# Projection in 64x64 tiles with three accumulation banks, one bank for scores, and key products one unit later

## The diff under test

A projection's 128 features are split: a matmul of the lower 64 features of quad q is issued beside one of the upper 64 features of quad q-1, which accumulates onto what the lower one left, behind a semaphore of its own. The projection rotates through three banks, and the scores keep one. Within a unit the order on TensorE is now: first projection, keys of the unit two before, second projection, spread weights (of the unit eight before), scores, which wait for the relu unit by unit. VectorE takes the quads one later and the maximum of the scores in the unit behind the scoring.

```diff
-DELAY = 7
+DELAY = 8
+HIST_BANKS = 3
...
-        hist_ps = psum("hist_ps", [128, 2, 512])
+        hist_ps = psum("hist_ps", [128, HIST_BANKS, 512])
...
-        score_ps = psum("score_ps", [128, 2, 512])
+        score_ps = psum("score_ps", [128, 512])
...
-                wait(pe, masked_summed, 2 * (g - 1))
-                for h in range(2):
-                    product = pe.matmul(hist_ps[64 * h:64 * h + 64, g % 2, 0:QCOLS], param("wi"),
-                                        history[:, slot, h, 2 * at:2 * at + 2, :].rearrange("f p s -> f (p s)"),
-                                        start=True, stop=True)
-                product.then_inc(hist_ready, 1)
+            def project(q):
+                if q < QUADS:
...
+                    wait(pe, masked_summed, 2 * (q - HIST_BANKS + 1))
+                    for h in range(2):
+                        product = half_product(q, h, 0)
+                    product.then_inc(lower_done, 1)
+                if q > 0:
+                    pe.wait_ge(lower_done, q)
+                    for h in range(2):
+                        product = half_product(q - 1, h, 1)
+                    product.then_inc(hist_ready, 1)
+
+            def half_product(q, h, upper):
+                unit, at = divmod(q, 2)
+                rows = slice(64 * upper, 64 * upper + 64)
+                return pe.matmul(hist_ps[64 * h:64 * h + 64, q % HIST_BANKS, 0:QCOLS], param("wi", rows),
+                                 history[rows, unit % LOAD_SLOTS, h, 2 * at:2 * at + 2, :].rearrange("f p s -> f (p s)"),
+                                 start=not upper, stop=bool(upper))
...
             def score(j):
-                pe.wait_ge(relu_done, UNIT_PAIRS * end)
-                wait(pe, max_ready, j - 1)
+                wait(pe, max_ready, j)
                 for k in range(end - start):
+                    pe.wait_ge(relu_done, UNIT_PAIRS * (start + k + 1))
...
             for unit in range(UNITS):
                 project(2 * unit)
...
+                if unit >= 2:
+                    keys(unit - 2)
                 project(2 * unit + 1)
...
+                if unit >= DELAY:
+                    spread_attn(unit - DELAY)
                 if unit in SCORED_IN:
                     score(SCORED_IN[unit])
-                if unit >= DELAY:
-                    spread_attn(unit - DELAY)
-                if unit >= 1:
-                    keys(unit - 1)
+            project(QUADS)
+            keys(UNITS - 2)
             score(LAST - 1)
             keys(UNITS - 1)
...
             for unit in range(UNITS):
+                if unit - 1 in SCORED_IN:
+                    maximum(SCORED_IN[unit - 1])
+                if unit > 0:
+                    masked_sum(2 * unit - 1)
                 masked_sum(2 * unit)
-                masked_sum(2 * unit + 1)
-                if unit in SCORED_IN:
-                    maximum(SCORED_IN[unit])
-                if unit >= DELAY:
-                    attended_sum(unit - DELAY, (0, 1, 2))
-                if unit in SCORED_IN:
-                    invert(SCORED_IN[unit])
-                if unit >= DELAY:
-                    attended_sum(unit - DELAY, (3,))
+                if unit - 1 in SCORED_IN:
+                    invert(SCORED_IN[unit - 1])
+                if unit >= DELAY:
+                    attended_sum(unit - DELAY)
```

More of the change, by code:

```diff
@@ L123, in build @@
         result = sb("result", [1, 2, HALF])
-        hist_ps = psum("hist_ps", [128, 2, 512])
+        hist_ps = psum("hist_ps", [128, HIST_BANKS, 512])
         key_ps = psum("key_ps", [128, 2, 512])
-        score_ps = psum("score_ps", [128, 2, 512])
+        score_ps = psum("score_ps", [128, 512])
         attn_ps = psum("attn_ps", [128, 2, 512])
         w1 = param("w1").rearrange("p (c n) -> p c n", c=3)
-        z1 = hist_ps[:, :, 0:HALF]
-        z2, z3, z4 = (score_ps[0:n, j % 2, :].rearrange("p (h n) -> p h n", h=2)
-                      for n, j in ((HID2, LAST - 1), (HID3, LAST - 1), (1, LAST)))
+        z1 = hist_ps[:, 0:2, 0:HALF]
+        z2, z3, z4 = (bank.rearrange("p (h n) -> p h n", h=2)
+                      for bank in (hist_ps[0:HID2, 2, :], hist_ps[0:HID3, 2, :], score_ps[0:1, :]))
         def superblock(unit):
@@ L143, in key_banks @@
         def key_banks(unit):
-            return hist_ps if unit == UNITS - 1 else key_ps
+            return hist_ps[:, 0:2, :] if unit == UNITS - 1 else key_ps
         warmup_cleared = sem("warmup_cleared")
@@ L166, in build @@
         cand_ready = sem("cand_ready")
+        lower_done = sem("lower_done")
         hist_ready = sem("hist_ready")
@@ L357, in _ @@
             act.wait_ge(cand_product, 1)
-            act.activation(cand[:, :], score_ps[:, 0, 0:HALF], ACT.Identity, bias=param("bi")).then_inc(cand_ready, 1)
+            act.activation(cand[:, :], score_ps[:, 0:HALF], ACT.Identity, bias=param("bi")).then_inc(cand_ready, 1)
             act.wait_ge(query_ready, 1)
@@ L379, in _, with keep_busy @@
         def _(pe):
-            def keep_busy(bank=1):
-                pe.matmul(score_ps[:, bank, 0:QCOLS], warmup[:, 0:128], warmup[:, :], start=True, stop=True)
+            def keep_busy():
+                pe.matmul(key_ps[:, 1, 0:QCOLS], warmup[:, 0:128], warmup[:, :], start=True, stop=True)
             def queries():
@@ L396, in queries @@
                 for h in range(2):
-                    product = pe.matmul(score_ps[64 * h:64 * h + 64, 0, 0:HALF], param("wi"),
+                    product = pe.matmul(score_ps[64 * h:64 * h + 64, 0:HALF], param("wi"),
                                         candT[:, h, :, :].rearrange("f g v -> f (g v)"), start=True, stop=True)
                 product.then_inc(cand_product, 1)
[L401 to L407, removed]
-                wait(pe, masked_summed, 2 * (g - 1))
-                for h in range(2):
-                    product = pe.matmul(hist_ps[64 * h:64 * h + 64, g % 2, 0:QCOLS], param("wi"),
-                                        history[:, slot, h, 2 * at:2 * at + 2, :].rearrange("f p s -> f (p s)"),
-                                        start=True, stop=True)
-                product.then_inc(hist_ready, 1)
+            def project(q):
+                if q < QUADS:
+                    unit, at = divmod(q, 2)
+                    if q == 0:
+                        pe.wait_ge(first_quad_landed, 16)
+                    elif at == 0 or q == 1:
+                        pe.wait_ge(batch_landed[unit % LOAD_SLOTS], 16 * (unit // LOAD_SLOTS + 1))
+                    wait(pe, masked_summed, 2 * (q - HIST_BANKS + 1))
[8 more added lines that the diff above has]
+            def half_product(q, h, upper):
+                unit, at = divmod(q, 2)
+                rows = slice(64 * upper, 64 * upper + 64)
+                return pe.matmul(hist_ps[64 * h:64 * h + 64, q % HIST_BANKS, 0:QCOLS], param("wi", rows),
+                                 history[rows, unit % LOAD_SLOTS, h, 2 * at:2 * at + 2, :].rearrange("f p s -> f (p s)"),
+                                 start=not upper, stop=bool(upper))
             def keys(unit):
@@ L431, in score @@
                 start, end = SB_START[j], SB_START[j + 1]
-                pe.wait_ge(relu_done, UNIT_PAIRS * end)
-                wait(pe, max_ready, j - 1)
+                wait(pe, max_ready, j)
                 for k in range(end - start):
+                    pe.wait_ge(relu_done, UNIT_PAIRS * (start + k + 1))
                     for c in range(4):
                         quad = (2 * (start + k) + c // 2) % HID_SLOTS
-                        product = pe.matmul(score_ps[32 * c:32 * c + 32, j % 2, 0:SEQ], wv_rows[:, c % 2, k, :],
+                        product = pe.matmul(score_ps[32 * c:32 * c + 32, 0:SEQ], wv_rows[:, c % 2, k, :],
                                             hidden[:, quad, c % 2, :], start=(k == 0), stop=(start + k == end - 1))
@@ L484, in mlp_stage @@
                     pe.wait_ge(x1_ready, n + 1)
-                    pe.wait_ge(max_ready, LAST)
+                    pe.wait_ge(masked_summed, 2 * QUADS)
                     pe.matmul(z2[:, :, pairs], param("w2"), x1[:, :, pairs], start=True, stop=True).then_inc(z2_ready, 1)
@@ L514, in _ @@
                     queries()
+                if unit >= DELAY:
+                    if unit == DELAY:
+                        pe.wait_ge(spread_made, 1)
+                    spread_attn(unit - DELAY)
                 if unit in SCORED_IN:
@@ L518, in _ @@
                         pe.wait_ge(cand_ready, 1)
+                        pe.wait_ge(query_ready, 1)
                     score(SCORED_IN[unit])
-                if unit >= DELAY:
-                    if unit == DELAY:
-                        pe.wait_ge(spread_made, 1)
-                        pe.wait_ge(query_ready, 1)
-                    spread_attn(unit - DELAY)
-                if unit >= 1:
-                    keys(unit - 1)
             first = UNITS - DELAY
+            project(QUADS)
```

(18 more changed lines are left out.)

## The program it belongs to

```python
cand = candidate_features @ Wi + bi                     # 512 x 64
hist = history_features @ Wi + bi                       # 512 x 200 x 64
hidden = relu((cand @ Wq)[:, None, :] + hist @ Wk)      # 512 x 200 x 64
scores = hidden @ Wv
mask = arange(200)[None, :] < history_length[:, None]
attn = softmax(where(mask, scores, -1e9), axis=1)
interest = einsum('bs,bse->be', attn, hist)
avg = sum(hist * mask[:, :, None], axis=1) / history_length[:, None]
x = concatenate([interest, cand, avg], axis=1)
# three layers: matmul, bias, batch norm, relu (128, 64, 32 wide)
return sigmoid(x @ Wo + bo)[:, 0]
```

## The kernel as it stood

| quantity | before |
|---|---|
| time, median of 3 runs | 210.33 us (209.76 to 211.14) |
| profiled execution, span | 207.3 us |
| TensorE matmul busy | 199.0 us (96%) |
| VectorE busy | 175.0 us (84%) |
| ScalarE busy | 105.7 us (51%) |
| chain that ended last, PE | 94% |
| of that chain: projection, keys, scores, spread weights | 46%, 22%, 12%, 8% |
| masked sum on VectorE (line 558), 256 times | 416 ns mean, 92.7 us |
| weighted sum on VectorE (line 571), 244 times | 358 ns mean, 75.2 us |
| mean DMA rate over the span | 259 GB/s |

### One profiled run, no edit

How to read it: one execution, slowest core, us unless ns; L and a number is a source line. 1 busy time by engine, 2 the same in 40 slices (tenths; PEclk the granted TensorE clock), 3 DMA queues, 4 the chain that set the end, 5 groups by cost and what they waited for, 6 DMA issues and landing times.

```text
span 207.3 us, 6381 instructions
## 1 busy us (share of the span) xinstructions
PE 199.0 (96%) x2124; PEld 76.1 (37%) x2124; DVE 175.0 (84%) x1083; ACT 105.7 (51%) x304; POOL 69.1 (33%) x124
## 2 busy tenths in 40 slices
PE   7999999999999999999999999999999999999763
PEld 3422333343433434343434334333434334343431
DVE  1458588989899898989899898989898998999970
ACT  2245355535465455555365553555454654546733
POOL 7910331816060422406060513315060604224710
PEclk9999999999999999999999999999999999999996
DMA  6999999797969798897979797987969795000000
GB/s 178 412 426 410 414 421 408 261 352 237 323 228 332 246 313 293 260 348 236 317 255 328 219 335 256 309 315 245 340 227 322 234 345 209 0 2 3 3 0 0
DMA packets 10225, 53.72 MB, mean 259 GB/s; under 512 B 1105, under 2 KB 2001, under 8 KB 10194
## 3 DMA queue, kind: packets, MB, share of 16 engines
q1 hardware_dynamic: 9906, 52.95, 71.6%
q10 hardware_dynamic: 288, 0.37, 0.6%
HBM read 53.32 MB, written 0.00 MB: 257 GB/s over the span
## 4 chain that ended last, share of the span: by engine, by line
PE 94%; ACT 2%; DVE 2%; issue 1%; ACTq 0%; DVEq 0%
PE hist_ps L411 46%; PE key_ps L426 22%; PE score_ps L438 12%; PE attn_ps L456 8%; PE score_ps L381 2%; ACT hidden L319 1%; DVE scratch L571 1%; PE hist_ps L469 1%; PE score_ps L487 1%; PE score_ps L495 1%; ACT x L335 1%; PE hist_ps L480 1%; ACT result L347 0%; DVE kept L558 0%; PE key_ps L456 0%
## 5 line engine op out<-in xcount | busy, mean ns | idle before, releaser
L319 ACT ACTIVATE hidden<-key_ps,query 128x200 f32<-128x200 f32 x252 | 87.1, 428 | 54.0 <-PE key_ps L426 53.8
L558 DVE SCALAR_TENSOR_TENSOR kept<-item,lens,hist_ps 128x200 f32<-128x200 f32 x256 | 92.7, 416 | 9.7 <-PE hist_ps L411 9.7
L411 PE MATMUL hist_ps<-history,params 128*64 128x400 f32 x512 | 100.3, 512 | 0.1
L571 DVE CUSTOM_DVE_ANT_0 scratch<-attn_ps,kept 128x200 f32<-128x200 f32 x244 | 75.2, 358 | 0.2 <-PE attn_ps L456 0.2
L426 PE MATMUL key_ps<-kept,params 64*64 64x400 f32 x504 | 54.8, 506 | 0.5 <-DVE kept L558 0.2
L411 PEld LDWEIGHTS hist_ps<-history,params 128*64 128x64 f32 x512 | 31.0, 136 | 64.4 <-issue 62.5
L264 POOL TENSOR_SCALAR attn<-weights,inv_sum 128x200 f32<-128x200 f32 x17 | 7.4, 435 | 121.3 <-DVE inv_sum L586 121.3
L438 PE MATMUL score_ps<-hidden,wv_rows 128*32 128x200 f32 x512 | 25.2, 336 | 1.3 <-ACT hidden L319 1.2
L327 ACT ACTIVATE weights<-scores,neg_max 128x200 f32<-128x200 f32 x17 | 7.9, 462 | 33.0 <-DVE neg_max L580 33.0
L456 PE MATMUL attn_ps<-parts,spread 64*64 64x200 bf16 x488 | 22.3, 258 | 0.0
L438 PEld LDWEIGHTS score_ps<-hidden,wv_rows 128*32 128x32 f32 x512 | 15.0, 109 | 16.1 <-ACT hidden L319 11.1
(11 more groups left out here) (67 smaller groups left out, 55.8 us busy)
## 6 DMA issues: line engine op xcount, KB each, us to landing
history<-history_dram SPq DMA_DIRECT2D x63, 800.0 KB, 5.2
history<-history_dram SPq DMA_DIRECT2D x2, 400.0 KB, 4.7
candT<-candidates_dram SPq DMA_DIRECT2D x1, 256.0 KB, 5.5
params<-parameters_dram SPq DMA_DIRECT2D x1, 248.5 KB, 12.4
params<-parameters_dram ACTq DMA_DIRECT2D x1, 226.5 KB, 2.6
lens_raw<-lengths_dram ACTq DMA_DIRECT2D x1, 136.5 KB, 3.7
probability<-result SPq DMA_DIRECT2D x1, 2.0 KB
```

What stands on the lines that cost most here:

```text
L319: act.activation(hidden[:, g % HID_SLOTS, v, :], banks[:, v, at * SEQ:(at + 1) * SEQ], ACT.Relu, bias=query[:, 2 * g + v:2 * g + v + 1]).t ...
L411: product = pe.matmul(hist_ps[64 * h:64 * h + 64, g % 2, 0:QCOLS], param("wi"), history[:, slot, h, 2 * at:2 * at + 2, :].rearrange("f p s ...
L558: dve.scalar_tensor_tensor(out=kept[:, g % KEPT_SLOTS, u, :], in0=item[:, :], scalar=pair_len[:, col:col + 1], in1=hist_ps[:, g % 2, u * S ...
L571: dve.tensor_tensor_reduce(scratch[:, at, v, :], banks[:, at, v * SEQ:(v + 1) * SEQ], kept[:, q % KEPT_SLOTS, v, :], 1.0, 0.0, ALU.mult, A ...
```

## Measured

New time over old: 1.020, so slower.

The changed kernel takes 214.99 us where the kernel before took 210.23 us beside it: a ratio of 1.020, 95% interval 1.016 to 1.025. That is slower by 1.6 to 2.5%, where 202.8 us was forecast. The profiled execution's span went from 207.3 to 213.0 us.

A forecast was written before the change was run, and what follows sets the result against it. The prediction took TensorE as the limit before and VectorE (2.66 us a unit) after: 2.71 us a unit with waits, 0.15 us less over some 55 units, 8 us, against about 0.5 us for the delay; 202.8 us, range 198.5 to 208.5.

The forecast's parts named there:

- That TensorE alone holds a unit, with VectorE next at 2.66 us: Loop: TensorE never rests in 2.86 us units; relieved to 2.60 us, it leaves VectorE's unchanged 2.66 us as the limit.
- the seams: TensorE between jobs in the loop: 0.3 us per unit without scores, streaming 2.2 us of 2.51, put down to tile-shape changes.
- That VectorE had 0.15 us of room in every unit: Loop: VectorE works 2.66 us of each 2.86 us unit, so units can shrink 0.15 us to 2.71 us with small waits.
- That a change of tile shape costs TensorE 0.15 us: TensorE in the loop: each shape change costs 0.15 us; 1.75 fewer per unit save 0.26 us.
- That the longer delay costs 0.5 us: Behind the loop: delay of eight adds one unit's four weighted sums, at most 0.36 us each, about 0.5 us net.
- The way to the other side: TensorE: seams are loads, now doubled for the projection, and upper halves wait; 0.06 us more per unit, 214 us; slower 0.10.

## Afterwards

### Why the prediction was wrong

**The main cause.** A unit is two quads of four users; every fourth unit also has the scores, the other three are called ordinary here. The change takes work from TensorE in a loop that TensorE does not hold alone. In the three ordinary units the keys fill two banks, ScalarE's four relus empty them, and the next keys' weights are loaded 0.11 us behind the end of the last relu. A round of this takes 2.49 us in both kernels, and the new order on TensorE does not touch it. So only the unit with the scores could get shorter (4.05 to 3.85 us from relu to relu), and VectorE's hand-over took these 0.2 us back in two of the others (2.66 and 2.52 us). Four units took 11.51 us before and 11.52 us after, and what was left of the change are its costs outside the loop: 4.8 us.

**That TensorE alone holds a unit, with VectorE next at 2.66 us: the step that failed.** The prediction read TensorE's busy share of 100% as the whole limit: without the seams a unit of 2.86 us on average would fall to 2.60 us on TensorE and so to VectorE's 2.66 us, 2.71 us with small waits, which is 0.15 us less in each of 55 units, or 8 us. TensorE's own pace in the kernel before is close to that reading: with VectorE's weighted sums cut and the key banks handed over one by one an ordinary unit still took 2.46 us. But the loop of keys and relu stood 0.03 us above it, and the prediction did not name it. With VectorE's weighted sums cut to 40 of 200 columns the kernel before kept its 11.50 us for four units, and the changed one fell only to 11.32 us, three times 2.49 and once 3.85 us, although TensorE was recorded busy for 40.00 of 40 us in it. Handing the two key banks over one by one brought that kernel to 10.97 us.

**That VectorE had 0.15 us of room in every unit: wrong as well.** Its 37.21 us of work in a window of 40 were spread over units of 2.86 us. The average is right and the reading is not: in an ordinary unit VectorE had 2.52 us of work without a pause (four masked sums at 0.34 us and four weighted sums at 0.29 us), and its idle time was 0.91 us in one place of four units, at the scoring, which TensorE runs in one piece of 1.5 us. The change left 0.87 us of it there. (From masked sum to masked sum the unit with the scores went from 3.95 to 3.85 us mostly because a reciprocal of 0.08 us now falls in the unit behind it.) In the changed kernel VectorE waited 0.57 us of that for the second projection, its masked sums came late, and the projection two units on waited 0.24 us for them; its keys and relus came 0.17 us late. With the spread weights ahead of the second projection and the weighted sums between the masked sums, four units took 11.31 us, the value of the relu loop, and the time was 212.2 us. With the key banks handed over one by one as well it was 11.19 us and 210.0 us, just below the kernel before (ratio 0.996, 0.993 to 0.999).

**That a change of tile shape costs TensorE 0.15 us: right about TensorE.** With the weighted sums cut and the key banks handed over singly the old program kept 2.46 us an ordinary unit, and the new one reached 2.18 us in a unit where nothing waited: 0.28 us for two changes of shape, 0.14 us each. The Trainium skill has the kind of cost, without a price, in TensorEngine Tiling (Array Packing), section Key Properties: "Changing tiling mode (not just tile) drains the TensorE". The traces agree in that in the kernel before the first load of the projection starts together with its first matmul, in the changed one 0.33 us ahead of it. The split of the features and the equal shape came in one edit, so neither was measured without the other. Over four units only 0.49 us of the expected 1.04 us (four times 0.26 us) appeared in these two kernels (11.46 against 10.97 us). The trace points to the relus for the rest: the second key bank's loads still start 0.49 us behind the start of the last relu in every ordinary unit. That was not tried further.

**That the longer delay costs 0.5 us: mis-sized.** The delay of the weighted sums, raised alone from seven to eight units in the kernel before, cost 2.2 us (213.2 against 210.95 us beside it, ratio 1.011, 1.007 to 1.015). The thought that VectorE would do earlier what it does not do late left out that the end is a chain of its own.

**Where the loss outside the loop lies** is read from the traces. The two profiled executions are 5.7 us apart and the medians 4.8 us, since that of the kernel before was a short one (207.3 us, where its executions had 207.3 to 209.8). VectorE's last weighted sum ends at 206.2 instead of 201.7 us. Of these 4.5 us, 1.85 us are more idle time before its first masked sum, 0.8 us idle up to the first weighted sum, 0.9 us idle behind the last masked sum, 0.9 us somewhat longer instructions; in the loop between them idle time is the same (12.22 against 12.15 us). Behind the last weighted sum the changed kernel needs 6.7 us, the one before 5.6 us. The kernel before with only the longer delay has three of these too (0.9 us more idle up to the first weighted sum, 0.6 us more behind the last masked sum, and 6.7 us behind the last weighted sum), so these can be put down to the delay. The changed kernel's own is the late start, which was not tried by itself: its first masked sum comes at 8.58 us instead of 7.01, since the first quad is complete only when the second quad's data has landed and its lower half has been issued. Some of that is spread between executions: the kernel before with the longer delay, whose start is the same program, had it at 7.52 us.

The granted clock fell to half at 202.4 us, with 10.5 us to go, where before it fell at 203.9 us with 3.4 us to go; in the changed kernel TensorE had been busy 4.58 of the 6 us before, with no rest above 1.42 us. The matmul pair of the output layer shows the price, first in the changed kernel:

```profile
207.93 1.65 PE L507 MATMUL score_ps<-x,params 32*1 32x448 f32 x2
```

and in the kernel before, mostly at the full clock:

```profile
203.01 0.92 PE L495 MATMUL score_ps<-x,params 32*1 32x456 f32 x2
```

**The way to the other side** that the prediction named, 214 us from twice as many weight loads and the upper halves' wait for the lower ones, comes near the time by luck and not by its mechanism: with twice the loads a unit took 2.18 us where nothing else waited, less than the 2.46 us of the old program.

### What to carry to other kernels

Read an engine's slack per stage, not as an average: an engine that is 93% busy may have no room at all in three stages of four. An engine that seems full can still be paced by a loop through another engine, as TensorE was with 40.00 of 40 us busy. To find the loop, look for a distance that stays the same to a hundredth in units of different length and in both kernels, such as the 0.11 us between the end of the last relu and the next keys' load, and for the buffer that it hands back. A steady program repeats every distance, so that a distance repeats in one kernel proves nothing; loosening the hand-over does. Before shortening one engine's program, write down what each of the other loops allows per round, and what a longer pipeline adds at the start and the end.

### What the runs showed of the hardware that was not expected

A change between tiles of 128x64 and 64x64 came with 0.14 us on TensorE (half of 2.46 less 2.18 us), while jobs in 64x64 tiles, float32 and bfloat16, followed each other without such a gap (a projection at 0.67 us, spread weights at 0.18 us). The granted clock fell to half during the last stage in every kernel here, and the output layer's pair of matmuls took 1.65 us there, against 0.92 us where the clock was still full for most of it. At the start the full clock is on record from 4.5 to 7.0 us in seven of the kernels and only from 13.8 and 13.9 us in the two changed kernels with VectorE's weighted sums cut short, which run the changed kernel's own program up to their first keys; their second unit came 3.2 us later.
